# Two quantised attentions rewritten: keys on partitions, three score passes and two exponentials

## What was changed

Both calls of `attention` are replaced by `quant_attention`, and the old function goes. Scores are computed three times: once with queries on the partitions, for the maxima alone, and twice turned, with keys on the partitions. The first turned pass has the maximum taken off and its exponentials are summed on TensorE; the logarithm of the sum, joined to the maximum and cut into three bf16 parts on GpSimd, is taken off the second turned pass, whose exponential is the probability in its steps. GpSimd then clips and rounds two head groups in one operation (1024 elements in the first stage, 768 in the second), and TensorE multiplies by the values without a turn back. In a step of the loop the first pass serves sequence t, the logarithm t-1, the second pass t-3 and the values t-4; both passes use the same two pairs of PSUM banks (`ST`). Keys and values are spread by DMA (values of the first stage by GpSimd). Rounding of the projections moves to VectorE and layer normalisation to GpSimd. The loop over sequences is written out. The diff, cut:

```diff
+class Quant:
+
+
+    def __init__(self, name, keys, key, ctx, wq, wk, wv, wo, ln, bias):
+        self.name, self.M, self.key, self.ctx = name, keys, key, ctx
+        self.wq, self.wk, self.wv, self.wo, self.ln, self.bias = wq, wk, wv, wo, ln, bias
+
+
+def quant_attention(nc, T, c):
+
+    M, own = c.M, c.ctx is None
+    NG, KR, HPG = 4, 32, 4
+    COLS = HPG * M
+    chunks = (0, N, 2 * N, 3 * N) if own else CHUNKS
+    NCH = len(chunks)
+    RT = N if own else ROWS_T
+    VW = 640 if own else NCH * D
+    SLOTS, PARTS = 3, 5
+    scale, unscale, wv, dw = (T[c.key + n] for n in ('_c', '_ic', '_wv', '_dw'))
...
+        E = sb("E", [128, NG, NCH, N])
+        p = sb("p", [128, NG, NCH, N])
+        pr = sb("pr", [128, 2, NG, NCH, N], FP16)
+        less = sb("less", [128, N], FP16)
...
+        S = ps("S", [128, 2, BANK])
+        ST = [ps(f"T{i}", [128, 2, BANK]) for i in range(2)]
+        P = ps("P", [128, BANK])
+        O = ps("O", [128, BANK])
+        d_out, t_out, y_out = O[:, 0:N], O[:, N:2 * N], O[:, 3 * N:3 * N + D]
+        m_out = O[:, 2 * N:2 * N + 64].bitcast(BF16)
...
+        def scores(b, u):
+            for g in range(2):
+                j = 2 * u + g
+                last = nc.tensor.matmul(S[:, g, 0:COLS].rearrange("p (i m) -> p i m", i=HPG), q_of(b, j),
+                                        k_rows(b, j), start=True, stop=True)
+            last.then_inc(*s_S.up())
+
+        def turned_scores(b, u, sel, n, done):
+            for ch in range(NCH):
+                for g in range(2):
+                    j = 2 * u + g
+                    nc.tensor.matmul(ST[u][0:RT, g, ch * N:(ch + 1) * N], k_chunk(b, j, ch), q_of(b, j),
+                                     start=(ch == 0), stop=False, skip_group_check=True)
+            for ch in range(NCH):
+                for g in range(2):
+                    j = 2 * u + g
+                    last = nc.tensor.matmul(ST[u][0:RT, g, ch * N:(ch + 1) * N], sel[KR * j:KR * j + KR, ch, :],
+                                            mT[KR * j:KR * j + KR, n % 2, :], start=False, stop=(ch == NCH - 1),
+                                            skip_group_check=True)
+            last.then_inc(*done.up())
...
+            def wait_turned_free(t, u, first):
+                if first:
+                    if inside(t - 4):
+                        pe.wait_ge(*s_e2.at(2 * (t - 4) + u + 1))
+                    elif t > 0:
+                        pe.wait_ge(*s_e1.at(2 * (t - 1) + u + 1))
+                elif inside(t):
+                    pe.wait_ge(*s_e1.at(2 * t + u + 1))
+                else:
+                    pe.wait_ge(*s_e2.at(2 * (t - 4) + u + 1))
...
+            for t in range(T0, T1):
+                if inside(t):
+                    wait_turned_free(t, 1, True)
+                    turned_scores(t, 1, sel1, t, s_R1)
+                b = t - 1
+                if inside(b):
+                    pe.wait_ge(*s_dT.at(b + 1))
+                    nc.tensor.transpose(t_out, dT[:, :], T['ident']).then_inc(*s_DT.up())
+                n = t + 1
+                if mixed(n):
+                    if inside(n):
+                        pe.wait_ge(*s_mp.at(n + 1))
+                    if inside(n - 3):
+                        pe.wait_ge(*s_L.at(PARTS * (n - 2)))
+                    if n > 0:
+                        pe.wait_ge(*s_mT.at(n))
+                    if t > B:
+                        pe.wait_ge(*s_lg.at(B))
+                        pe.wait_ge(*s_x.at(t - 5))
+                    nc.tensor.transpose(m_out, mpb[:, n % 2, :, :].rearrange("p j r -> p (j r)"),
+                                        T['identb'][:, :]).then_inc(*s_M.up())
+                b = t - 5
+                if inside(b):
+                    pe.wait_ge(*s_oT.at(b + 1))
+                    if b > 0:
+                        pe.wait_ge(*s_x.at(b))
+                    nc.tensor.matmul(y_out, oT[:, b % 2, :], mat(c.wo), start=True, stop=True).then_inc(*s_y.up())
+                if inside(t + 2):
+                    pe.wait_ge(*s_mx.at(2 * (t + 2) + 1))
+                    scores(t + 2, 1)
+                if inside(t - 3):
+                    wait_turned_free(t, 0, False)
+                    pe.wait_ge(*s_mT.at(t + 1))
+                    turned_scores(t - 3, 0, sel2, t, s_R2)
...
+                if inside(t + 3):
+                    b = t + 3
+                    if b % 4 == 0:
+                        pe.wait_ge(*s_clip.at(3 * (b // 4) + 2))
+                        pe.wait_ge(*s_kbd[b // 4 % SLOTS].at(64 * (b // 4 // SLOTS + 1)))
+                    if b > 0:
+                        pe.wait_ge(*s_mx.at(2 * b))
+                    scores(b, 0)
+                if inside(t - 3):
+                    wait_turned_free(t, 1, False)
+                    turned_scores(t - 3, 1, sel2, t, s_R2)
+                if inside(t):
+                    pe.wait_ge(*s_e1.at(2 * t + 2))
+                    if t > 0:
+                        pe.wait_ge(*s_lg.at(t))
+                    pe.wait_ge(*s_mT.at(t + 2))
+                    if inside(t - 5):
+                        pe.wait_ge(*s_x.at(t - 4))
+                    for ch in range(NCH):
+                        for j in range(NG):
+                            last = nc.tensor.matmul(d_out[KR * j:KR * j + KR, :], d_chunk(ch), E[0:RT, j, ch, :],
+                                                    start=(ch == 0), stop=(ch == NCH - 1), skip_group_check=True)
+                    last.then_inc(*s_den.up())
+                b = t - 4
+                if inside(b):
+                    pe.wait_ge(*s_pr.at(2 * b + 2))
+                    pe.wait_ge(*s_vz[b // 4 % SLOTS].at((1 if own else 96) * (b // 4 // SLOTS + 1)))
+                    wait_projection_copied(t)
+                    if b > 0:
+                        pe.wait_ge(*s_oT.at(b))
+                    for j in range(NG):
+                        nc.tensor.matmul(P[KR * j:KR * j + KR, 0:N], vn[0:M, b // 4 % SLOTS, b % 4, j:j + 125:4],
+                                         less[0:M, :], start=True, stop=False, skip_group_check=True)
+                    for ch in range(NCH):
+                        for j in range(NG):
+                            last = nc.tensor.matmul(P[KR * j:KR * j + KR, 0:N], v_chunk(b, j, ch),
+                                                    pr[0:RT, b % 2, j, ch, :], start=False, stop=(ch == NCH - 1),
+                                                    skip_group_check=True)
+                    last.then_inc(*s_pv.up())
+                if inside(t + 1):
+                    pe.wait_ge(*s_mT.at(t + 2))
+                    wait_turned_free(t + 1, 0, True)
+                    turned_scores(t + 1, 0, sel1, t + 1, s_R1)
...
+            def probs(b, u):
+                act.wait_ge(*s_R2.at(2 * b + u + 1))
+                if b > 0:
+                    act.wait_ge(*s_pr.at(2 * (b - 1) + u + 1))
+                nc.scalar.activation(p[0:RT, 2 * u:2 * u + 2, :, :].rearrange("p j c q -> p j (c q)"),
+                                     ST[u][0:RT, :, 0:NCH * N], ACT.Exp, scale=scale[0:RT]).then_inc(*s_e2.up())
+
+            nc.scalar.preload_act_table_set('natural_log_exp_and_others')
+            for t in range(T0, T1):
+                if inside(t):
+                    for u in range(2):
+                        act.wait_ge(*s_R1.at(2 * t + u + 1))
+                        if u == 0 and t > 0:
+                            act.wait_ge(*s_den.at(t))
+                        nc.scalar.activation(E[0:RT, 2 * u:2 * u + 2, :, :].rearrange("p j c q -> p j (c q)"),
+                                             ST[u][0:RT, :, 0:NCH * N], ACT.Exp, scale=scale[0:RT])\
+                            .then_inc(*s_e1.up())
+                b = t - 1
+                if inside(b):
+                    act.wait_ge(*s_DT.at(b + 1))
+                    if mixed(t + 1):
+                        act.wait_ge(*s_mT.at(t + 2))
+                    if inside(t - 5):
+                        act.wait_ge(*s_x.at(t - 4))
+                    if b > 1:
+                        act.wait_ge(*s_L.at(PARTS * (b - 2) + 1))
+                    nc.scalar.activation(lg[:, b % 2, :, :], t_out.rearrange("p (j r) -> p j r", j=NG)[:, :, 0:HPG],
+                                         ACT.Ln, scale=dw).then_inc(*s_lg.up())
+                if inside(t - 3):
+                    probs(t - 3, 0)
...
+                    probs(t - 3, 1)
...
+            def round_probs(b, u):
+                pool.wait_ge(*s_e2.at(2 * b + u + 1))
+                if b > 1:
+                    pool.wait_ge(*s_pv.at(b - 1))
+                nc.gpsimd.tensor_scalar(pr[0:RT, b % 2, 2 * u:2 * u + 2, :, :].rearrange("p j c q -> p (j c q)"),
+                                        p[0:RT, 2 * u:2 * u + 2, :, :].rearrange("p j c q -> p (j c q)"),
+                                        255.0, HALF_ONE, ALU.min, ALU.add).then_inc(*s_pr.up())
...
+                b = t - 1
```

(80 more changed lines are left out.)

794 lines of the change are left out of this document (255 added, 539 removed).

## The program it belongs to

```python
def _fq(x, delta, zp, n_bits):
    xi = _round_ste(x / delta) + zp
    xq = jnp.clip(xi, 0.0, 2.0 ** n_bits - 1.0)
    return (xq - zp) * delta

sim = jnp.einsum('bhid,bhjd->bhij', _fq(q, dq, 128.0, 8), _fq(k, dk, 128.0, 8)) * SCALE
attn = jax.nn.softmax(sim, axis=-1)
out = jnp.einsum('bhij,bhjd->bhid', _fq(attn, dw, 0.0, 8), _fq(v, dv, 128.0, 8))
return out.transpose(0, 2, 1, 3).reshape(b, n, D) @ wo + bo

h1 = _ln(x, ln1_g, ln1_b)
x = _attn(h1, h1, a1_wq, a1_wk, a1_wv, a1_wo, a1_bo, d_q1, d_k1, d_v1, d_w1) + x
h2 = _ln(x, ln2_g, ln2_b)
x = _attn(h2, context, a2_wq, a2_wk, a2_wv, a2_wo, a2_bo, d_q2, d_k2, d_v2, d_w2) + x
```

## Where the time went without the edit

| What | Value |
| --- | --- |
| time, median of 3 runs (lowest to highest) | 2200.5 us (2198.17 to 2203.11) |
| the profiled execution: time, span | 2202.14 us, 2200.2 us |
| mean granted TensorE clock | 0.944 |
| busy in the span: PE, DVE, ACT, POOL | 84%, 72%, 66%, 31% |
| first quantised stage, from its first instruction to its end | 43 to about 558 us |
| second quantised stage | 584 to 984 us |
| sum over the keys, VectorE, first stage (L628) | 1207 ns, 128 times |
| half exponential of 103 x 768 in the later stages (L970) | 736 ns |

### One profiled run, no edit

The page is one execution under the profiler, slowest core; times in us unless marked ns, Lnnn a source line. Parts: engine busy times, 40 slices in busy tenths (PEclk is TensorE's granted clock), DMA queues, the critical chain, the costliest instruction groups (busy, mean ns, idle before and its releaser), DMA issues. The chain is left out here.

```text
span 2200.2 us, 68589 instructions
## 1 busy us (share of the span) xinstructions
PE 1858.5 (84%) x23056; PEld 1330.7 (60%) x23056; DVE 1582.8 (72%) x4551; ACT 1457.6 (66%) x3656; POOL 685.3 (31%) x1447
## 2 busy tenths in 40 slices
PE   1777777777688888878998999799999998999990
PEld 0444444444465666655665777488888675888880
DVE  4999999999699999985544777466665001666658
ACT  1888888888499999973333777466666442666660
POOL 0344444444144544442101222222222221222223
PEclk9999999999699999988997999799999997999995
DMA  5000000000000000000000000000000000000002
GB/s 185 1 1 0 0 0 0 0 0 1 1 2 0 0 0 0 0 1 1 0 0 1 3 3 3 4 11 11 12 12 11 1 0 4 11 12 12 12 10 77
DMA packets 54877, 22.26 MB, mean 10 GB/s; under 512 B 42256, under 2 KB 50512, under 8 KB 54544
## 3 DMA queue, kind: packets, MB, share of 16 engines
q1 hardware_dynamic: 53088, 15.97, 3.2%
q10 hardware_dynamic: 1584, 3.48, 0.5%
HBM read 10.19 MB, written 4.19 MB: 7 GB/s over the span
## 5 line engine op out<-in xcount | busy, mean ns | idle before, releaser
L832 PE MATMUL cross_T<-cross_qT,cross_kbd 32*103 32x128 f32 (+1 forms) x4096 | 320.5, 285 | 0.3
L1047 POOL TENSOR_TENSOR cross_kbd<-cross_kT,consts 128x308 f32<-128x308 f32 (+1 forms) x192 | 117.7, 615 | 580.7 <-PE cross_T L837 574.4
L825 PE MATMUL cross_S<-cross_kbd,cross_qT 32*128 32x308 f32 (+1 forms) x1536 | 277.9, 438 | 6.5 <-DVE cross_mx L1083 5.1
L1105 DVE TENSOR_REDUCE cross_mx<-cross_S 128x8 f32<-128x616 f32 (+1 forms) x192 | 133.0, 692 | 148.1 <-PE cross_S L825 148.1
L832 PEld LDWEIGHTS cross_T<-cross_qT,cross_kbd 32*103 32x103 f32 (+1 forms) x4096 | 236.9, 160 | 1.9 <-ACT cross_mT L960 0.8
L415 ACT ACTIVATE self_pq<-self_ex,self_rq 128x128 f16<-128x128 f32 x768 | 237.1, 394 | 0.6 <-DVE self_rq L662 0.6
L415 ACT ACTIVATE cross_pq<-cross_ex,cross_rq 128x77 f16<-128x77 f32 x768 | 205.2, 353 | 0.8 <-DVE cross_rq L662 0.8
L1083 DVE TENSOR_REDUCE cross_mx<-cross_S 128x8 f32<-128x616 f32 (+1 forms) x192 | 132.3, 689 | 92.1 <-PE cross_S L825 89.6
L825 PEld LDWEIGHTS cross_S<-cross_kbd,cross_qT 32*128 32x128 f32 x1536 | 119.4, 188 | 117.5 <-issue 111.9
L869 PE MATMUL cross_O<-cross_E,cross_vz 103*32 103x128 f32 (+1 forms) x5120 | 183.4, 279 | 2.8 <-DVE cross_o L1119 2.6
L371 ACT ACTIVATE self_ex<-self_S,qc 128x1024 f32<-128x1024 f32 x128 | 142.5, 1113 | 60.6 <-PE self_S L242 54.3
(11 more groups left out here) (199 smaller groups left out, 4973.8 us busy)
## 6 DMA issues: line engine op xcount, KB each, us to landing
out<-fin_y SPq DMA_DIRECT2D x16, 256.0 KB, 2.3
cross_vz<-cross_vf SPq DMA_DIRECT2D x64, 38.5 KB
mats<-in_mats ACTq DMA_DIRECT2D x1, 1216.0 KB, 8.3
cross_vz<-cross_vf SPq DMA_DIRECT2D x32, 26.0 KB
cross_vz<-cross_vf SPq DMA_DIRECT2D x32, 25.5 KB
L_ff_w<-in_L_ff_w ACTq DMA_DIRECT2D x3, 256.0 KB, 14.1
rows<-in_rows ACTq DMA_DIRECT2D x1, 576.0 KB, 12.2
L_ff_w<-in_L_ff_w ACTq DMA_DIRECT2D x1, 512.0 KB, 13.3
```

The lines of the kernel that those rows point to most:

```text
L825: last = nc.tensor.matmul(S[:, g, 0:COLS], q_of(b, j), k_of(b, j), start=True, stop=True)
L832: nc.tensor.matmul(ST[u][0:RT, g, t * N:(t + 1) * N], k_of(b, j)[:, c0:c0 + RT], q_of(b, j), start=(t == 0), stop=False, skip_group_check= ...
L1105: nc.vector.tensor_reduce(mx[:, b % 2, 0:2, :], SV, AXX, ALU.max).then_inc(*s_mx.up())
```

## Measured

Change in run time: +16.4%.

| What | Before | After |
| --- | --- | --- |
| median, us (lowest to highest) | 2201.81 (2198.17 to 2204.79) | 2562.53 (2559.82 to 2564.64) |
| ratio, 95% interval | | 1.1639 (1.1617 to 1.166) |
| span of the profiled execution, us | 2200.2 | 2561.0 |
| mean granted TensorE clock | 0.944 | 0.774 |
| busy: PE, DVE, ACT, POOL | 84, 72, 66, 31% | 83, 50, 47, 56% |

The kernel became 361 us slower: 184 us in the first stage and 171 in the second. Outside them nothing of size changed.

The account below looks back on a forecast made before the run. VectorE was taken to bound both quantised stages, ScalarE close behind; after the change four engines near 5 us. Saving 211 us less some 25 gave 186 us: predicted 2015 us, 8 in 10 within 1945 to 2100.

Parts of the forecast that it names:

- the sizing of the rounding: First stage, GpSimd: rounding 2 x 1024 elements put at 2.3 us a sequence, from 373 ns for 128.
- the other engines near 5 us a sequence: First stage, per sequence: VectorE 4.7 us, ScalarE's exponentials and logarithm 4.9, TensorE 4.8.
- the steps, with hand-overs: Step a sequence: 5.6 us against 7.7 in the first quantised stage, 4.6 against 5.8 in the second.
- 4.8 were estimated: First stage, TensorE: three score passes, sums and values at 4.8 us a sequence, estimated from the float32 stage.
- ScalarE's wait for TensorE in the hand-overs: Between last second-pass scores and next first pass, ScalarE waits during TensorE's sums and values: about 0.8 us.
- the old step of the second stage: Second quantised stage before the change: 35 maxima in 100 us, taken as 5.8 us a sequence.
- the 211 forecast: Saving of both quantised stages before fills and drains: 64 x 2.1 + 64 x 1.2 = 211 us.
- fills and drains: Longer fills and drains of the two stages, taken off the saving: some 25 us.
- The exponentials of the second stage: Second stage, ScalarE: four 768-wide exponentials of about 0.8 us each.
- The rival it named: Chain from maximum to transpose overruns its three-sequence lag; steps of 8 and 6 us, about 2245 us; slower 0.05.

## Afterwards

### Why the prediction was wrong

**The main cause.** The kernel became 361 us slower because GpSimd's rounding, minimum with 255 and then add 1024, takes 3.63 us for 1024 columns and 2.78 for 768, twice a sequence, and so GpSimd, busy 94 and 93 us of a 100 us window in the two stages, sets their steps at 10.1 and 8.2 us where the old stages took 7.7 and about 6.0. With only the operation pair changed to multiply and add, which leaves out the clip at 255, the operations took 1.05 and 0.83 us, the steps 5.3 and 4.8, and the kernel 2025.3 us: 8% faster than before. A kernel with quick pairs alone that keeps the clip was not tried.

**The step that failed** was the sizing of the rounding: "GpSimd rounds 2 x 1024 elements, which I put at 2.3 us from 373 ns for 128". It measured 7.3 us. The 373 ns row was for multiply by the row's scale and add 1024; the change needs minimum and add. Between 768 and 1024 columns GpSimd takes 3.3 ns a column for minimum and add and 0.84 for multiply and add. The row had the right types and the wrong operations. For its own pair the price was right: with a second multiply and add of the kernel before, 4928 columns wide,

```profile
L1300 POOL TENSOR_SCALAR chT<-chT,vecs 128x4928 f32<-128x4928 f32 x1 | 4.5, 4492 | 0.0
```

it comes to (4492 - 373) / 4800 = 0.86 ns a column and 2.3 us for twice 1024, and with multiply and add the two roundings took 2.1. Split back into 128 columns, minimum and add took 640 ns where the old rows have 373. Input type and the order of the two operations did not matter.

The Trainium skill, GPSIMD Engine Reference, section 4.1 (Engine selection), calls GpSimd roughly line-rate for elementwise work with one input, next to VectorE. This case agrees for multiply and add (1.05 us for 1024 columns) and for minimum and maximum (1.04), and disagrees for minimum and add: 3.64 us, where VectorE took 0.69 for the same work. The measurement decides.

**What held.** The prediction put the other engines near 5 us a sequence, and the steps, with hand-overs, at 5.6 and 4.6 us; with the quick pair they measured 5.3 and 4.8, and its forecast of 2015 us stands beside 2025. TensorE, at 97 and 99 us of a window, is then the fullest engine: 5.1 us of a step in the first stage, where 4.8 were estimated. ScalarE's wait for TensorE in the hand-overs, put at 0.8 us a step, came to 0.65 (12.3 us in 19 waits).

That 2025 lies so near 2015 is partly luck. The prediction took 5.8 us for the old step of the second stage; its 128 maxima start from 591.5 to 969.4 us, about 6.0 a sequence. The steps of the quick pair then save 64 x 2.4 + 64 x 1.2, about 230 us, more than the 211 forecast. The two stages became only 181 us shorter (515 to 386 and 400 to 348), so fills and drains cost about 50 us, twice the 25 they were put at. The exponentials of the second stage, put at about 0.8 us, took 0.90; the 736 ns given above for 103 x 768 is a mean over two shapes, and that shape alone took 813.

**The rival it named** was the wrong one. It said the slower case would be the chain through maximum, exponential, sum, logarithm and five GpSimd operations overrunning its three-sequence lag. The five operations take 1.5 us a step, and with the quick pair the same chain, with the same lag, ran at steps of 5.3 and 4.8 us. The steps did lengthen, but from one operation's price.

**The clock.** While TensorE waited for GpSimd its granted clock averaged 0.63 and 0.53 of full over 100 us of each stage, between the levels of 1.2 and 2.4 GHz; with the quick pair, and TensorE busy 97 and 99 us in 100, it was 1.00. Lost clock did not set the step: it came back without a change to any matmul.

**Half measures.** With half of the rounding moved to VectorE, which does one in 0.69 us, the kernel took 2203.8 us, level with before: GpSimd still held the step of the first stage, at 6.8 us and 93% busy.

### What to carry to other kernels

Price a GpSimd operation by a row with the same pair of operations, not only the same shape and types: here minimum and add cost 3.3 ns a column, multiply and add 0.84. When work moves to an engine that was idle, its new total a step is the first sum to bound from above, since an engine at 42% has room for little at four times the price. When an engine near 94% is found, change only its costliest operation to a quick one and see whether the stage follows, before blaming chains and clocks.

### What the runs showed of the hardware

- Of five pairs on GpSimd's scalar operation, multiply and add, and minimum and maximum, ran at 0.83 to 0.84 ns a column, and minimum and add at 3.3 in either order. The fifth, the normalisation's subtract and multiply with a scalar a row, took 803 ns for 128 x 128 float32, against 373 for multiply and add with float16 output; it was not run by itself. Why GpSimd takes four times as long for minimum and add, no run shows.
- A quick GpSimd operation can hold up a small VectorE one. With minimum and maximum, VectorE's subtraction of 128 x 16 elements, both inputs in on-chip memory, ends with GpSimd's roundings (timeline of that kernel):

```profile
303.15 2.08 POOL L413 TENSOR_SCALAR self_pr<-self_p 128x1024 f16<-128x1024 f32 x2
304.03 0.19 DVE L527 CAST self_mp<-self_mx 128x16 bf16<-128x16 f32 x1
304.25 1.00 DVE L529 TENSOR_TENSOR self_mp<-self_mx,self_mp 128x16 bf16<-128x16 f32 x1
305.18 0.28 DVE L535 COPY self_dT<-self_O 128x128 f32<-128x128 f32 x1
```

  The subtraction started in the second rounding and ended at 305.25, as the roundings did at 305.23. The Trainium skill, GPSIMD Engine Reference, section 1 (Specifications), says that GpSimd shares its ways into this memory with VectorE and that VectorE operations with two such inputs contend with it; this trace agrees, with 1.00 us for an operation that took 0.18 elsewhere.

  It depends on what GpSimd runs. With minimum and maximum, all 44 subtractions of the first stage that started inside a rounding took about 1.0 us; with multiply and add, all 26 such in the second stage took about 0.8. Beside minimum and add, 58 of the 64 subtractions of the first stage started inside a rounding and none took more than 0.18 us. The copy of 128 x 16 elements ahead of it, with one input, was held beside minimum and add too, over 0.5 us in 26 of 59 cases in the second stage. What decides it is open.
